# The second cross attention as a fixed pipeline of heads

## What was changed

The next batch's key units and query units are put into the steps of the heads (`order`, `QSTEP`), four key units in each of the steps 0 to 12. For that the context and the norms are held twice. The step is written out for all 16 heads, and the loop holds two batches. The roots of the norms move to GpSimd as a power of -0.5. The maximum over the tiles is a tree of elementwise maxima. The weighted sum is turned: the probabilities are now TensorE's stationary operand (two halves of the queries, 13 tiles each), and 129 columns of context pass through, the last of them ones, which gives the denominators. The quotient is taken by VectorE, transposed by TensorE, and multiplied with `vo`; the outputs of the 16 heads are accumulated in PSUM and added to `keep_x` once for each batch. The copy of the head's weights on GpSimd is dropped. The subtraction and the exponential are cut by halves of the queries and no longer by tiles.

The core of the diff (of the steps of ScalarE and TensorE, the new code alone):

```diff
-    QK_AT = 2
-    RK1 = 9
-    SPLIT = 7
...
+    def order(h, more):
+
+        out = ["S0", "S1", "S2", "S3", "K0", "S4", "S5", "K1", "S6", "K2", "K3", "Q"]
+        if not more:
+            return [x for x in out if x[0] == "S"] if h < H - 1 else []
+        return [x for x in out if x[0] == "S" or (x[0] == "K" and h < KT) or (x[0] == "Q" and h in QSTEP)]
...
+        def sequences(eng, steps):
+
+
+            steps(0, 0, True)
+            with eng.Fori(0, (B - 2) // 2) as j:
+                steps(2 * j + 1, 1, True)
+                steps(2 * j + 2, 0, True)
...
+                def key_roots(t, par, reduced):
+                    pool.wait_ge(unit_red, reduced)
+                    chain.link(nc.gpsimd.tensor_tensor(kss[:, t, :], kss[:, t, :], eps[:, 0:H], ALU.add))
+                    nc.gpsimd.tensor_tensor(rk[:, par, t, :], kss[:, t, :], half[:, 0:H], ALU.pow).then_inc(rk_ready, 1)
...
+                def tree(par, part, bank):
+
+                    dve.wait_ge(drained, bank)
+                    if part == 0:
+                        chain.link(nc.vector.tensor_tensor(most[:, :, :], sc[:, par, 0:3, :], sc[:, par, 3:6, :], ALU.max))
+                    elif part < 3:
+                        chain.link(nc.vector.tensor_tensor(most[:, :, :], most[:, :, :], sc[:, par, 3 + 3 * part:6 + 3 * part, :], ALU.max))
+                        if part == 2:
+                            chain.link(nc.vector.tensor_tensor(most[:, 0, :], most[:, 0, :], most[:, 1, :], ALU.max))
+                    else:
+                        chain.link(nc.vector.tensor_tensor(most[:, 2, :], most[:, 2, :], sc[:, par, KT - 1, :], ALU.max))
+                        nc.vector.tensor_tensor(mx[:, :], most[:, 0, :], most[:, 2, :], ALU.max).then_inc(max_ready, 1)
...
+                    def normalise(n):
+                        dve.wait_ge(pv_done, n + 1)
+                        chain.link(nc.vector.reciprocal(rden[:, :], pV[:, :, HD]))
+                        nc.vector.tensor_tensor(pe_q[:, :, :], pV[:, :, 0:HD], bcast(rden[:, :], HD), ALU.mult).then_inc(pe_ready, 1)
...
-                    def total(h, par):
-
-                        n = b * H + h
-                        dve.wait_ge(probs_ready, 2 * n + 2)
-                        if not first(h):
-                            dve.wait_ge(den_psum, n)
-                        nc.vector.tensor_reduce(den[:, :], sc[:, par, 0:KT, :].rearrange("p t q -> p q t"), AX.X, ALU.add).then_inc(sum_ready, 1)
...
                         for t in range(TB):
...
-                        for lo, hi in ((0, SPLIT), (SPLIT, KT)):
-                            z = sc[:, par, lo:hi, :]
-                            nc.vector.tensor_tensor(z, z, pM[:, 1, :].unsqueeze(1).to_broadcast([P, hi - lo, S]), ALU.subtract).then_inc(sub_ready, 1)
...
+                            z = sc[:, sp_, :, t * P:(t + 1) * P]
+                            nc.vector.tensor_tensor(z, z, pM[:, 1, t * P:(t + 1) * P].unsqueeze(1).to_broadcast([P, KT, P]),
+                                                    ALU.subtract).then_inc(sub_ready, 1)
+                        if h == 0 and not first:
+                            dve.wait_ge(out_psum, b)
+                            xb = k.x[:, ds(b * TB - TB, TB), :] if not isinstance(b, int) else k.x[:, (b - 1) * TB:b * TB, :]
+                            nc.vector.tensor_tensor(xb, xb, pO[:, :, :], ALU.add).then_inc(out_added, 1)
...
+                        def exponentials(t):
+                            act.wait_ge(sub_ready, n * TB + (t + 1))
+                            z = sc[:, sp_, :, t * P:(t + 1) * P]
+                            nc.scalar.activation(z, z, ACT.Exp).then_inc(probs_ready, 1)
+
+                        if ahead and not first:
+                            act.wait_ge(pv_done, n)
+                        scores(0, 1)
+                        if not first:
+                            columns(pe_c[:, :], pQ[:, 0, :], q_event(b, h, "P", more))
+                        scores(2)
+                        exponentials(0)
+                        scores(3)
+                        unit_squares("K0")
+                        exponentials(1)
+                        scores(4, 5)
+                        unit_squares("K1")
+                        scores(6)
+                        if h == 1 and more:
+                            columns(xnT[:, :, :], pQ[:, :, :], q_event(b, h, "X", more))
+                        if more or h < H - 2:
+                            columns(qT[:, :], pQ[:, 0, :], q_event(b, h, "T", more), gg[:, 0:1])
+                        unit_squares("K2")
+                        if more or h < H - 2:
+                            columns(qe[:, sp_, :], pQ[:, 1, :], q_event(b, h, "E", more))
+                        unit_squares("K3")
+                        if "Q" in order(h, more):
...
+                def output(b, h, event):
+
+
+                    pe.wait_ge(q_drained, event)
+                    if h == 0 and not (isinstance(b, int) and b == 0):
+                        pe.wait_ge(out_added, b)
+                    for t in range(TB):
+                        last = pe.matmul(pO[:, t, :], pe_c[:, t * P:t * P + P], vo[:, h, :], start=h == 0 and t == 0, stop=h == H - 1,
+                                         skip_group_check=True)
+                    if h == H - 1:
+                        last.then_inc(out_psum, 1)
...
+                        def weighted(t):
+                            pe.wait_ge(probs_ready, n * TB + (t + 1))
+                            for kt in range(KT):
+                                last = pe.matmul(pV[:, t, 0:HD + 1], sc[:, sp_, kt, t * P:(t + 1) * P], eK[:, par, kt, 0:HD + 1],
+                                                 start=kt == 0, stop=kt == KT - 1)
+                            if t == TB - 1:
+                                last.then_inc(pv_done, 1)
...
+                        pair(0, 1)
+                        if not first:
+                            event = q_event(b, h, "P", more)
+                            pe.wait_ge(q_drained, event - 1)
+                            pe.wait_ge(pe_ready, n)
+                            for t in range(TB):
+                                last = pe.transpose(pQ[:, 0, t * P:t * P + P], pe_q[:, t, :], k.ident[:, :])
+                            last.then_inc(q_filled, 1)
                         pe.wait_ge(mdiag_ready, n + 1)
                         pe.matmul(pM[:, 1, :], ones_bf[:, :], mdiag[:, :, :], start=True, stop=True).then_inc(shift_psum, 1)
...
+                        if not first:
+                            output(b, (h - 1) % H, q_event(b, h, "P", more))
+                        keys("K0")
+                        weighted(0)
+                        pair(4, 5)
+                        keys("K1")
+                        weighted(1)
+                        pair(6)
+                        if h == 1 and more:
+                            x_columns(b + 1, q_event(b, h, "X", more))
+                        if more or h < H - 2:
+                            queries_T(n + 2, sp_, q_event(b, h, "T", more))
+                        keys("K2")
+                        if more or h < H - 2:
+                            queries_e((h + 2) % H, q_event(b, h, "E", more))
+                        keys("K3")
+                        if "Q" in order(h, more):
+                            g, t = QSTEP[h]
+                            at_, count = bank("Q")
+                            query_unit(g, t, at_, count)
+                        if ahead:
+                            max_T(n + 1)
```

More of the change, by code:

```diff
@@ L1605, in cross_attention_1, with fill, unit @@
     HC = C // HD
-    QU, KU = TB * CG, KT * CG
-    UN = QU + KU
-    SU = (KT + 1) // 2
     NB = 4
+    EP = 132
+    PAIRS = (KT + 1) // 2
     EPS = 1e-5
     NEG = -1e30
-    QK_AT = 2
-    RK1 = 9
-    SPLIT = 7
+    NQU, NKU = TB * CG, KT * CG
+    UN = NQU + NKU
+    QSTEP = {4: (0, 0), 5: (0, 1), 8: (1, 0), 9: (1, 1), 12: (2, 0), 13: (2, 1), 14: (3, 0), 15: (3, 1)}
+    def order(h, more):
[3 more added lines that the diff above has]
+        return [x for x in out if x[0] == "S" or (x[0] == "K" and h < KT) or (x[0] == "Q" and h in QSTEP)]
+    def fill(b, h, x, more):
+        n = sum(len(order(i, more)) for i in range(h)) + order(h, more).index(x) + 1
+        return b * FILLS + (UN + PAIRS + n)
+    def unit(b, h, x, more):
+        before = [y for i in range(h) for y in order(i, more) if y[0] != "S"]
+        here = [y for y in order(h, more) if y[0] != "S"]
+        return b * UN + (UN + len(before) + here.index(x) + 1)
+    FILLS = sum(len(order(i, True)) for i in range(H))
+    assert FILLS % NB == 0 and UN % NB == 0
     with Scope(nc, "xb") as s:
@@ L1645, in cross_attention_1 @@
-        pMb = pM[:, 0, :].bitcast(BF16)
[L1647 to L1664, removed]
+        qss, rq, kss, rk = s.sb("qss", [P, TB, H]), s.sb("rq", [P, TB, H]), s.sb("kss", [P, KT, H]), s.sb("rk", [P, 2, KT, H])
```

(164 more changed lines are left out.)

438 lines of the change are left out of this document (166 added, 272 removed).

## The computation

```python
q = (hidden_states @ Wq).reshape(B, Sq, H, D)
k = (encoder_hidden_states @ Wk).reshape(B, Skv, H, D)
v = (encoder_hidden_states @ Wv).reshape(B, Skv, H, D)
q = rmsnorm(q, gq)
k = rmsnorm(k, gk)
scores = jnp.einsum('bqhd,bkhd->bhqk', q, k) * scale
attn = jax.nn.softmax(scores, axis=-1)
out = jnp.einsum('bhqk,bkhd->bqhd', attn, v)
out = out.reshape(B, Sq, H * D)
return out @ Wo
```

## Where the time went without the edit

| | value |
|---|---|
| median of three executions | 6468.86 us |
| all three | 6471.41, 6468.86, 6450.2 us |
| the profiled execution, its span | 6471.4 us |
| PE busy, over the span | 4954.5 us (77%) |
| DVE busy | 4494.5 us (69%) |
| ACT busy | 2682.0 us (41%) |
| POOL busy | 389.3 us (6%) |
| mean granted TensorE clock, over the span | 0.874 |

### One profiled run, no edit

How to read it: one execution, slowest core, us unless ns; L and a number is a source line. 1 busy time by engine, 2 the same in 40 slices (tenths; PEclk the granted TensorE clock), 3 DMA queues, 4 the chain that set the end, 5 groups by cost and what they waited for, 6 DMA issues and landing times. The chain is left out here.

```text
span 6471.4 us, 75991 instructions
## 1 busy us (share of the span) xinstructions
PE 4954.5 (77%) x23041; PEld 3059.4 (47%) x23041; DVE 4494.5 (69%) x6758; ACT 2682.0 (41%) x4837; POOL 389.3 (6%) x440
## 2 busy tenths in 40 slices
PE   7857788778877759515878787787877878787788
PEld 4433333333333346302565656656565565656544
DVE  3346665666566442257897989979798897989865
ACT  2314554555455321102545445454544545445400
POOL 0000000000000050220000000000000000000000
PEclk9977898889888879756999999999898998999889
DMA  0000000000000116530000000000000000000000
GB/s 17 0 15 6 6 6 1 6 6 6 1 6 3 72 75 205 151 102 10 0 0 11 0 10 0 5 5 0 10 0 10 0 0 10 0 10 0 0 6 13
DMA packets 81382, 127.66 MB, mean 20 GB/s; under 512 B 13848, under 2 KB 67392, under 8 KB 79808
## 3 DMA queue, kind: packets, MB, share of 16 engines
q1 hardware_dynamic: 71936, 99.79, 4.8%
q0 software_dynamic: 9216, 25.18, 1.1%
HBM read 91.90 MB, written 33.03 MB: 19 GB/s over the span
## 5 line engine op out<-in xcount | busy, mean ns | idle before, releaser
L1997 PE MATMUL xb_pS<-xb_qe,xb_eT 128*128 128x256 f32 x3328 | 881.6, 416 | 6.1 <-ACT xb_sq L1865 6.1
L1897 ACT ACTIVATE xb_sc<-xb_pS,xb_rk 128x256 f32<-128x256 f32 x1536 | 618.9, 476 | 569.3 <-DVE xb_den L1794 456.7
L2017 PE MATMUL xb_pV<-xb_sc,xb_eK 128*128 128x256 f32 x3328 | 837.6, 393 | 10.4 <-ACT xb_sc L1906 6.5
L1997 PEld LDWEIGHTS xb_pS<-xb_qe,xb_eT 128*128 128x128 f32 x3328 | 690.1, 211 | 121.8 <-ACT xb_sq L1865 12.7
L1794 DVE TENSOR_REDUCE xb_den<-xb_sc 128x256 f32<-128x3328 f32 x128 | 744.1, 5814 | 0.0
L2017 PEld LDWEIGHTS xb_pV<-xb_sc,xb_eK 128*128 128x128 f32 x3328 | 621.4, 194 | 119.5 <-ACT xb_sc L1906 42.5
L750 ACT ACTIVATE xa_probs<-xa_pS 128x512 f32<-128x512 f32 x832 | 495.8, 597 | 437.2 <-PE xa_pS L868 437.0
L653 DVE TENSOR_REDUCE xa_mpart<-xa_pM 128x1 f32<-128x1024 f32 x256 | 313.3, 1224 | 316.3 <-PE xa_pM L849 314.1
L879 PE MATMUL xa_pY<-xa_probs,xa_va 128*32 128x256 f32 x3328 | 529.5, 402 | 1.3
L1826 DVE TENSOR_TENSOR xb_sc<-xb_sc,xb_pM 128x1792 f32<-128x1792 f32 (+1 forms) x256 | 471.7, 1884 | 34.1 <-PE xb_pM L2011 30.0
L1906 ACT ACTIVATE xb_sc<-xb_sc 128x1792 f32<-128x1792 f32 (+1 forms) x256 | 407.1, 1591 | 88.9 <-DVE xb_sc L1826 88.6
(11 more groups left out here) (459 smaller groups left out, 7004.0 us busy)
## 6 DMA issues: line engine op xcount, KB each, us to landing
exp_wa<-in_moe_w13T SPq DMA_DIRECT2D x64, 352.0 KB, 3.2
expert_in<-route_zeros SPq DMA_DIRECT2D x4, 2048.0 KB, 13.7
exp_xs<-expert_in SPq DMA_DIRECT2D x64, 128.0 KB, 2.1
exp_wb<-in_moe_w2T SPq DMA_DIRECT2D x64, 128.0 KB, 2.1
expert_out<-exp_yo SPq DMA_DIRECT2D x64, 128.0 KB, 1.9
xb_eT<-in_ctxT SPq DMA_DIRECT2D x8, 800.5 KB, 4.2
xa_eT<-in_ctxT SPq DMA_DIRECT2D x24, 256.0 KB, 2.7
xb_eK<-in_ctx_rows SPq DMA_DIRECT2D x8, 768.0 KB
```

The lines of the kernel that those rows point to most:

```text
L1897: ins = nc.scalar.activation(dst, src, ACT.Copy, scale=r)
L1997: last = pe.matmul(pS[:, u % NB, (kt % 2) * S:(kt % 2) * S + S], eT[:, kt * P:kt * P + P], qe[:, par, :], start=True, stop=True)
L2017: last = pe.matmul(pV[:, :], eK[:, kt, :], sc[:, par, kt, :], start=kt == 0, stop=kt == KT - 1)
```

## Measured

Run time went down by 8.6%.

The kernel after takes 5904.9 us (median of four executions, 5904.0 to 5907.1), against 6465.3 us before: a ratio of 0.914 (95% interval 0.9126 to 0.9154), or 560 us less (the kernel before ran a fourth time here, which moved its median from 6468.9 to 6465.3 us). The profiled execution's span is 5905.3 us.

What follows compares the result with a forecast made beforehand. With VectorE relieved, TensorE was to set the end: preparation 50 us, first units and scores 75, 7 x 310 and a last batch of 255 make a stage of 2550 against 3120, so 5900 us, 8 in 10 between 5780 and 6070.

Steps and rivals of the forecast that it cites:

- VectorE falls to about 12 us a head: VectorE in a head: without the 5.82 us sum and with maxima about halved, it needs about 12 us of 18.93.
- VectorE is then off the path: Heads of the second cross attention: VectorE and ScalarE, each about 12 us a head, no longer set the time; TensorE does.
- The turned sum costs 5.7 us a head, as the old one did: Weighted sum on TensorE: 52 passes at 0.11 us cost 5.7 us, as the 26 at 0.216 did.
- What the prediction feared most: Turned sum: load and pass don't overlap, 0.2 us or more each, about 5 us a head; with 1 us of waits, about 6600.
- A batch takes 310 us: Full batch of 16 heads with key and query units: 302 us of TensorE at clock 0.9 plus 8 of waits.
- 272 us of TensorE work: TensorE in a batch: 16 x 13.3 = 213 for heads, 104 key passes 45, 32 query passes 14.
- 30 us more for a granted clock of 0.9: TensorE in a batch: a clock of 0.9 rather than 0.92 turns 272 us into 302.
- 8 us of waits: TensorE in a batch: 8 us of waiting, which brings 302 us to 310.
- mostly after the maximum in the steps without keys: Place of a batch's 8 us of TensorE waits: mainly behind the maximum, in steps holding no key units.
- 13.3 us of work: TensorE in a head: 26 score passes 5.6, sum 5.7, output 0.9, small products 1.1 us.
- The stage's ends: Outside the 7 x 310 us: preparation about 50 us, first batch's units and scores 75, last batch 255.
- The granted clock falls as TensorE fills up: TensorE over the stage: nearly always busy, it is granted a clock of 0.9 rather than 0.92.

## Review

### Why the prediction was right, and which of its terms cancelled

The main cause of the 560 us is that VectorE no longer bounds a head. Before, it was busy for 2727 of the stage's 3120 us, with 5.8 us for the sum of the probabilities and 6.5 us for the strided maxima in each head of 18.9 us. With only these two reductions put back on it, the changed kernel took 6254 us instead of 5905; with them gone and the units left ahead of the heads, as before, it took 6092 us against 6465. What the two are worth depends on the rest: 349 us with the units in the steps, 633 us (6725 against 6092) with the units ahead. Where the units stand is the second cause: moved into the steps they gave the last 187 us. In one batch measured in both places, TensorE idled 9 us less inside the steps and 10 us less at the seam between two batches, and was busy for 7 us less at a higher clock.

**VectorE falls to about 12 us a head: right.** In full batches it was busy for 1144.7 us over 96 heads, 11.9 us each. ScalarE had 12.1 us. The Trainium skill, page "VectorE: DVE Perf Modes", section "Rules for kernel authors", names `tensor_reduce` as VectorE's slowest operation and advises to restructure where it is hot. The trace agrees: the two strided reductions took 3.29 and 3.20 us, the tree of elementwise maxima over the same 13 tiles 0.95 + 0.96 + 0.95 + 3 x 0.42 = 4.1 us.

**VectorE is then off the path: only in part.** The prediction treated the halved maxima as relief of a bound. They also shorten a chain: with the strided maxima alone put back, VectorE was busy for only 71% and the kernel still took 104 us more, because 3.2 instead of 0.85 us then stood between the last score and the transpose of the maximum, for which TensorE began to wait. With the sum alone put back it waited there too (80 us more). In the full batches either cost about 0.5 us a step; 44 of the 104 us and 31 of the 80 fell into the last batch, whose steps have no units to put into the wait.

**The turned sum costs 5.7 us a head, as the old one did: right in kind, slightly low.** It was sized from transposes with 128 columns and their own load, 0.11 us each. Its two halves of 26 passes took 3.01 us (4405.77 to 4408.78) and 2.91 us (4411.36 to 4414.27), so 5.9 us a head and 3.5 us a batch more. What the prediction feared most, that weight load and pass run one after the other at 0.2 us, did not occur. By its own terms, 6 us more on each of 128 heads, that case comes to about 6670 us rather than 6600.

**A batch takes 310 us: the sum was right (313.5 us), but by terms that missed and cancelled, which is luck.** The prediction took 272 us of TensorE work, 30 us more for a granted clock of 0.9, and 8 us of waits. Measured were 285 us busy at a clock of 1.00 and 29 us idle. So the work was 13 us too low (3.5 of them the turned sum; the rest was not traced), the clock 30 us too high, and the waits 21 us too low.

The step that failed is that the waits lie "mostly after the maximum in the steps without keys". In the three steps without keys of the batch measured they were 8.9 us, as forecast; but another 18.9 us lay in the thirteen steps with keys, which the prediction had put at almost nothing. From 3500 to 5300 us TensorE waited for the quotient alone for 109.5 us, in 91 waits, one in nearly every step. In its order it transposes the quotient after the first two score pairs, and VectorE makes the quotient behind the next maximum, but first it sums the squares of the step's last unit. In the step shown the maximum's transpose starts on TensorE at 4417.28 and VectorE turns to it only at 4418.79, after waiting 0.81 us for those squares. In the last batch, with the same order and no units, it does so 0.33 us after TensorE starts the transpose, and the wait for the quotient is absent. So the units that fill TensorE's gaps also open this one; no run moved the squares behind the quotient, so what that would save is not shown. A head of the last batch, without units, takes 16.35 us and not the 13.3 us of work that the prediction added up: 14.3 busy and 2.1 idle.

**The stage's ends: right within 20 us.** The last batch was put at 255 us and took 257; preparation, first units and first scores took about 105 us (3045 to 3150) where 50 + 75 were allowed.

**The granted clock falls as TensorE fills up: wrong in sign.** It rose from 0.92 (stage before, TensorE busy 2484 of 3120 us) to 0.99 (2301 of 2560 us). When the waits came back, so did the lower clock: 0.95 with both reductions back, 0.88 with the units ahead of the heads as well.

**What the prediction did not see: the pieces are not additive.** With both reductions back and the units ahead, the kernel took 6725 us, 256 more than before. The new order of a step passes the next head's last scores only after the weighted sum, and VectorE's own sum there stood ahead of the second half of the maximum, so TensorE waited up to 6.4 us for that. With the old order and the sum behind the maximum the time fell to 6514 us; which of the two gave how much of the 211 us is not told apart. What was left of the change then (turned sum with its ones column, roots on GpSimd, output in PSUM, written-out steps) brought no gain of its own where VectorE is full: 45 us more than the kernel before.

### What to carry to other kernels

Size a pipelined step by each engine's sum, but check what stands ahead of each hand-over too. Maxima that added 2.4 us of work a head ahead of a hand-over cost as much in the full batches (8 us a batch) as a sum that added 5.8 us, and more in the batch without units (44 against 31 us). Two pieces of work that each nearly fit into an engine's idle time need not fit together; undoing them one by one then understates what they are worth (80 + 104 against 349 us). And when one engine is relieved, work of a separate stage can be spread over the steps of the next bound engine, here for another 187 us, a good part of it from waits at the seam between two batches. What is spread also adds work to the other engines: ask what that work stands ahead of.

### What the runs showed of the hardware

TensorE's granted clock stayed at 1.00 over six batches in which it was busy for 91% and never idle for more than 4 us at a time, and fell where long waits recurred. In the kernel with both reductions back on VectorE and the units ahead of the heads, eight score passes took 3.32 us right after 6.44 us of idling and 1.89 us some 3 us later. The granted clock was 0.57 in the first stretch and 1.00 in the second, so most of the first ran at the lower level of 1.2 GHz and all of the second at 2.4 GHz. The Trainium skill, page "TensorE: Matmul & The Clock Gate", section "What's actually happening", says that the throttled state is the default and activity releases it; the trace agrees with these rows.

A float32 weight load of 128 columns and a pass of 129 columns overlap: 0.112 to 0.116 us for the pair in two series of 26, though the load's record alone reads 0.19 us. The length of a record is not its cost in a series.

GpSimd's power took 3.06 us in the mean for 16 elements on each of 128 partitions (104 times) and 1.69 us for 8 (32 times). It stayed hidden behind steps of 18.7 us and more.
